# Three staging places instead of two for query and key projections, and gated expert output kept in its gate row

**Trace summary.** How to read it: one execution, slowest core, us unless ns; L and a number is a source line. 1 busy time by engine, 2 the same in 40 slices (tenths; PEclk the granted TensorE clock), 3 DMA queues, 4 the chain that set the end, 5 groups by cost and what they waited for, 6 DMA issues and landing times.

```text
span 236.4 us, 4114 instructions; the slowest of 8 cores (229.5 to 236.4 us)
## 1 busy us (share of the span) xinstructions
PE 217.9 (92%) x1250; PEld 183.1 (77%) x1250; DVE 183.4 (78%) x390; ACT 171.1 (72%) x361; POOL 174.1 (74%) x235
## 2 busy tenths in 40 slices
PE   7899889999989999999979998999899985999983
PEld 6587769877768877888668878888788965888882
DVE  2888899779857778698857978798849976598954
ACT  2587999669944997678945997688858894399621
POOL 8567829998688969898689959996899676427400
PEclk9999999999999999999999999999999999799998
DMA  5385099347792287717892289419861798020211
GB/s 138 89 199 116 5 186 229 57 132 142 150 209 56 64 179 161 179 44 158 90 262 49 80 193 225 86 47 195 192 149 44 144 218 173 20 73 9 83 44 44
DMA packets 17397, 29.05 MB, mean 123 GB/s; under 512 B 2300, under 2 KB 7136, under 8 KB 17376
## 3 DMA queue, kind: packets, MB, share of 16 engines
q1 hardware_dynamic: 14944, 24.57, 47.4%
q10 hardware_dynamic: 2432, 4.23, 7.0%
HBM read 14.32 MB, written 0.31 MB: 62 GB/s over the span
## 4 chain that ended last, share of the span: by engine, by line
PE 45%; ACT 14%; POOL 10%; issue 10%; DVE 7%; DMA 6%; SPq 4%; ACTq 1%; DVEq 0%; POOLq 0%
PE ps L1035 12%; PE ps L1002 7%; PE ps L1015 6%; PE ps L956 5%; DMA k_c<-k_hi 4%; PE ps L958 4%; PE ps L957 4%; ACT pT_hi L626 4%; ACT prb L615 4%; ACT h_st L591 3%; SPq L350 2%; POOL k_lo L502 2%; DVE pT_lo L793 2%; ACT hid_hi L597 2%; PE ps L1045 1%
## 5 line engine op out<-in xcount | busy, mean ns | idle before, releaser
L782 DVE CUSTOM_DVE_ANT_0 prb<-ps,mask 128x1024 f32<-128x1024 f32 (+1 forms) x64 | 52.2, 817 | 14.5 <-PE ps L1002 14.0
L615 ACT ACTIVATE prb<-prb,nmax 128x1024 f32<-128x1024 f32 (+1 forms) x64 | 53.0, 828 | 13.8 <-DVE nmax L782 12.9
L793 DVE TENSOR_TENSOR pT_lo<-ps,pT_hi 128x256 fp32r<-128x256 f32 (+1 forms) x96 | 54.3, 592 | 11.0 <-ACT pT_hi L626 10.1
L626 ACT ACTIVATE pT_hi<-ps 128x256 fp32r<-128x256 f32 (+1 forms) x96 | 47.8, 515 | 19.5 <-PE ps L1015 19.1
L1015 PE MATMUL ps<-ident,prb 128*128 128x128 f32 x320 | 48.1, 274 | 1.8 <-DVE vv L774 1.1
L1015 PEld LDWEIGHTS ps<-ident,prb 128*128 128x128 f32 x320 | 38.0, 141 | 9.1 <-DVE vv L774 1.7
L1035 PE MATMUL ps<-pT_hi,vv 128*128 128x256 f32 (+2 forms) x120 | 37.5, 329 | 0.0
L1035 PE MATMUL ps<-pT_lo,vv 128*128 128x256 f32 (+2 forms) x120 | 36.3, 324 | 0.0
L1002 PE MATMUL ps<-k_hi,q_zd 128*128 128x256 f32 (+1 forms) x96 | 29.7, 364 | 1.0 <-DVE nmax L782 0.5
L768 DVE SCALAR_TENSOR_TENSOR hid_lo<-h_st,rb,hid_hi 128x512 fp32r<-128x512 f32 x32 | 29.5, 928 | 0.0
L1002 PE MATMUL ps<-k_c,q_zd 128*128 128x256 f32 (+1 forms) x96 | 29.0, 356 | 0.0
(11 more groups left out here) (149 smaller groups left out, 484.9 us busy)
## 6 DMA issues: line engine op xcount, KB each, us to landing
w_raw<-w SPq DMA_DIRECT2D x16, 256.0 KB, 6.7
q_zd<-q_hi SPq DMA_DIRECT2D x15, 256.0 KB, 3.5
k_c<-k_lo SPq DMA_DIRECT2D x15, 256.0 KB, 3.9
k_c<-k_hi SPq DMA_DIRECT2D x15, 256.0 KB, 4.6
r_bc<-recip_rows ACTq DMA_DIRECT2D x15, 256.0 KB, 4.2
g_bc<-gate_rows SPq DMA_DIRECT2D x9, 256.0 KB, 5.4
q_zd<-q_lo SPq DMA_DIRECT2D x16, 128.0 KB, 3.5
wqk_raw<-w_qk SPq DMA_DIRECT2D x8, 128.0 KB, 4.1
```

The source lines that it names most:

```text
L615: nc.scalar.activation(v, v, ACT.Exp, bias=nmax[:, m], scale=-1.0, accum_out=rsum[:, head % 4, slot:slot + 1]).then_inc(exp_done, 1)
L626: nc.scalar.activation(pT_view(pT_hi[head % 2], unit, c), chunk_view(unit, c), ACT.Copy).then_inc(t_hi, 1)
L782: nc.vector.tensor_tensor_reduce(prb[slot_of(unit)][:, :], score_view(unit), mask[:, NK - n:NK], 1.0, MASKED, ALU.add, ALU.min, nmax[:, m] ...
L793: nc.vector.tensor_tensor(pT_view(pT_lo[head % 2], unit, c), chunk_view(unit, c), pT_view(pT_hi[head % 2], unit, c).bitcast(F32), ALU.subt ...
```

**Old kernel.**

| what | value |
|---|---|
| time before, median of 3 runs | 239.5 us (239.06 to 240.99) |
| the profiled execution's own time | 238.23 us |
| its span on the slowest core (core 2) | 236.4 us, cores 229.5 to 236.4 |
| PE (TensorE matmul) busy | 217.9 us, 92% |
| DVE (VectorE) busy | 183.4 us, 78% |
| ACT (ScalarE) busy | 171.1 us, 72% |
| POOL (GpSimd) busy | 174.1 us, 74% |
| `qk_st` copies by ACT (L609) | x20, 592 ns each, 14.3 us idle before them, of which 9.6 until POOL's k_lo (L502) |
| granted TensorE clock of core 2 | 0.988 of full speed |

**Task.**

```python
xn = layernorm(x)
q, k, v = (xn @ w).reshape(4, 1024, 16, 64) for w in (w_q, w_k, w_v)
att = softmax(where(causal, (q / 8) @ (k / 8).T, -inf))
attn = (att @ v).reshape(4, 1024, 1024) @ w_u + b_u

xn2 = layernorm(xn) * gamma + beta
probs = softmax(xn2 @ Wr + br);  scores, idx = top_k(probs, 2)
full = relu(xn2 @ W1[e] + b1[e]) @ W2[e] + b2[e]          # all 8 experts
c = relu(b1) @ W2 + b2
ffn = xn + sum_k scores_k * (full[idx_k] - c[idx_k] + c.sum())
return x + attn + ffn
```

**Modification.** The staging tile gets three places of 512 columns instead of two. The copy of projection n now goes to place n modulo 3 and waits until GpSimd has read projection n - 3, not n - 2. The tile `gated` goes away: VectorE multiplies the expert output with its gate row and writes the product over the row in `g_bc`, and the add reads it there. The load of a later gate row into that place therefore waits for the add of expert e - 2 (`acc_step`) and no longer for the multiply (`y_gated`). The work of every engine and the bytes moved stay as they are, and so does the SBUF taken by the two tiles together.

```diff
-        qk_st = sb("qk_st", [P, 2, 512])
+        qk_st = sb("qk_st", [P, 3, 512])
...
-        gated = sb("gated", [P, NQ])
...
             def load_gates(e):
                 if e >= 2:
-                    sp.wait_ge(y_gated, e - 1)
+                    sp.wait_ge(acc_step, acc_no("y", e - 2))
...
-                src = qk_st[:, n % 2, :]
+                src = qk_st[:, n % 3, :]
...
             def stage_qk(n):
                 act.wait_ge(qk_ready, n + 1)
-                if n >= DIRECT + 2:
-                    act.wait_ge(qk_lo, n - 1)
-                nc.scalar.activation(qk_st[:, n % 2, :], ps[:, ring_bank("qk", n), :], ACT.Copy).then_inc(qk_staged, 1)
+                if n >= DIRECT + 3:
+                    act.wait_ge(qk_lo, n - 2)
+                nc.scalar.activation(qk_st[:, n % 3, :], ps[:, ring_bank("qk", n), :], ACT.Copy).then_inc(qk_staged, 1)
...
-                nc.vector.tensor_tensor(gated[:, :], ps[:, O_BANK, :], g_bc[:, e % 2, :], ALU.mult).then_inc(y_gated, 1)
+                gated = g_bc[:, e % 2, :]
+                nc.vector.tensor_tensor(gated, ps[:, O_BANK, :], gated, ALU.mult).then_inc(y_gated, 1)
                 dve.wait_ge(y_gated, e + 1)
-                nc.vector.tensor_tensor(acc[:, :], acc[:, :], gated[:, :], ALU.add).then_inc(acc_step, 1)
+                nc.vector.tensor_tensor(acc[:, :], acc[:, :], gated, ALU.add).then_inc(acc_step, 1)
```

**Predicted.** The prediction took TensorE to bound the kernel. Later waits at most about 0.3 us each and two early ones perhaps 0.5 us each, less some given back, were summed to a 0.7 us gain: 238.8 us, range 236.9 to 240.3 us.

**After the run.** The kernel now needs 1.3% more time.

| | before | after |
|---|---|---|
| median, 6 runs each in all | 240.25 us | 242.7 us |
| ratio, with its 95% interval | | 1.013, 1.0086 to 1.0174 |
| profiled execution's own time | 238.23 us | 242.57 us |
| its span on the slowest core (core 2 in both) | 236.4 us | 240.8 us |
| mean span of the eight cores | 233.2 us | 238.3 us |

The change did what it was to do: ScalarE no longer waits for a staging place. The kernel became 1.3% slower all the same, outside the forecast range.

The account below looks back on a forecast made before the run.

Parts of the forecast that it names:

- Where the change acts, TensorE bounds the kernel: Middle iterations: TensorE is busy 25.66 of 26.56 us, 25.29 of 27.02 and 24.99 of 25.60, so it sets the time.
- three iterations that begin at 78.0 us: The middle iterations, lasting 26.56, 27.02 and 25.60 us, from which the prediction read TensorE's busy and idle time.
- ScalarE's 9.6 us of waiting: Third staging copy of an iteration: five waits for GpSimd's first split, longest 3.1 us, all to leave ScalarE's idle time.
- five us or more to spare for ScalarE: Middle iterations: ScalarE was said to have five us or more to spare in each.
- GpSimd does not start earlier: GpSimd's three splits: taken in order and late for other reasons, so the spreading transfers behind them keep their times.
- The gain of 0.7 us from the removed wait: Third staging copy: the part of ScalarE's 9.6 us of waiting claimed to lie on TensorE's path, net of time given back.
- three waits of 0.3 us, two of 0.5 us: Gain per staging wait: later ones about 0.3 us each at most, the two long, early ones perhaps 0.5 us each.
- the 1.2 us taken off again: Next wait for the score minima: some of the gain is given back there; the prediction stated no size for it.
- The gate row costs nothing: Gate step: multiply and add keep their sizes; the gate load's extra vector operation ended most of an iteration earlier; no cost.
- The rival named in the prediction: Earlier ScalarE copies and exponents make VectorE's and GpSimd's work collide; head-output waits grow, 240.6 us; slower by over 1%: 0.07.

**Why the prediction was wrong.**

The forecast was 238.8 us, a gain of 0.7 us, with 236.9 to 240.3 us as its range; the changed kernel took 242.7 us, 1.3% more than before.

**The main cause.** The changed kernel lets ScalarE run on at the end of each iteration, and with it TensorE. ScalarE issues the load of the reciprocal row for the even heads (256 KB) in the middle of a burst of transfers that SyncE has started for GpSimd. Before, the wait for a staging place tied ScalarE to GpSimd's loop, and this load came 0.2 to 0.7 us behind the load of the expert weights w_1 in the second iteration; without the wait it came 0.1 to 1.2 us ahead of it, on all eight cores, and in the next iteration only 0.0 to 1.9 us behind the load of the query and key weights w_qk instead of 3.4 to 3.9 us. GpSimd then waited longer for its weights: 19.8 us a core for w_qk instead of 17.1, and 2.2 us before the w_1 splits instead of 0.3, together 4.6 us, beside a mean span that grew by 5.0 us. GpSimd's next splits, and the spread copies of queries and keys behind them, came late, and TensorE waited 6.3 us a core for them instead of 0.2. (Of this, 1.2 us is a pause at 60 to 62 us, where TensorE had only run ahead.) Three runs show it: with the wait alone put back the ratio to before was 1.0026 (0.9956 to 1.0096); with the wait left out and the reciprocal row's load put behind the w_1 load it was 0.9915 (0.9872 to 0.9957); with the gate row alone changed it was 0.9987 (0.9925 to 1.005).

**"Where the change acts, TensorE bounds the kernel": half right, and the half that was missing decided.** TensorE was busy about 25 of 26 to 27 us in an iteration, but GpSimd's loop took nearly as long: 22 to 23 us of work and 2 to 2.5 us of waiting for the w_qk load, which is issued only after the spread copies. With its other waits that left it 1.3 to 1.4 us of an iteration to spare. The trace of the kernel before showed it: GpSimd waited 16.3 us for w_qk on core 2, and the chain of work that ended last ran through GpSimd, SyncE's issues and transfers from 26 to 78 us, as its longest pieces show:

```profile
50.39 1.30 POOL q_lo L502
52.35 1.30 POOL k_lo L502
53.67 0.62 SPq L350
...
63.73 10.59 DMA k_c<-k_hi
74.49 0.63 POOL k_hi L500
```

The prediction took TensorE's busy time from three iterations that begin at 78.0 us, where this part of the chain ends, while 5.8 of ScalarE's 9.6 us of waiting lie ahead of that (3.1 us ahead of the copy at 49 us and 2.7 us ahead of the one at 77 us). Its five us or more to spare for ScalarE were 4.9 us in the first of the three, which changes nothing.

**GpSimd does not start earlier, "so the spreading transfers behind the splits keep their times": this is the step that failed.** It followed the semaphores, and by those GpSimd's splits indeed depend on nothing that the change touches. But the loop also goes through the DMA engines, which ScalarE's load shares. From the spread copies issued at 53 to 55 us to the next ones it took 28.6 us instead of 26.8 us (mean of the cores), and over five such turns 3.7 us were added.

**The gain of 0.7 us from the removed wait: nothing was measured.** That most of ScalarE's 9.6 us of waiting on core 2 is off the path was right, but no part of it shows in the time. With the reciprocal row's load put behind the w_1 load in SyncE's queue, the kernel had the ratio 0.9874 (0.9833 to 0.9915) with the wait and 0.9915 (0.9872 to 0.9957) without. Nor did ScalarE's idle time shrink by the 9.6 us: on core 2 it stood 14.3 us ahead of its staging copies before and 13.2 us after, now until TensorE had the projection ready. The sum itself was loose: its terms come to 1.9 us (three waits of 0.3 us, two of 0.5 us), and the 1.2 us taken off again stood on no row.

**The gate row costs nothing: right** (0.9987 with that part alone).

**The rival named in the prediction** had ScalarE's earlier work disturb VectorE and GpSimd, so that waits for the normalised head output grow. The direction was right and the mechanism was not: GpSimd's wait for that output hardly grew (6.9 to 7.3 us a core), what ran early was a DMA issue, and what it disturbed was transfers.

**Loads from two queues delay each other.** In the second iteration on core 2, GpSimd waited 2.07 us for the w_qk load on SyncE's queue while the reciprocal row's load on ScalarE's came 3.3 us behind it, and 4.19 us when it came 1.9 us behind. In the iteration after that the mean wait of the eight cores was 2.6 us before the change, 3.9 us after it, and 2.3 us with the reciprocal row's load put behind the w_1 load. The page "DMA: Bandwidth & Descriptors" of the Trainium skill, section "Issuing engines are not separate DMA queues", says that DMAs started by the scalar, sync or gpsimd engine run on the same 16 DMA engines and interleave. The trace agrees, with 4.19 against 2.07 us.

**What stays open.** Part of the loss is TensorE's clock. The mean granted clock of the cores fell from 0.998 to 0.984, which over 238 us is at most 3.3 us of full-speed time, some of it inside the pauses, where it costs nothing (on core 2 it was 0.72 in TensorE's pause from 141.7 to 146.4 us). No run kept TensorE busy during the pauses, so how the 3 us are shared between the late spread and the clock was not measured. Both have the same origin: with the wait put back the clock is 0.997 and the wait for k_c 0.1 us, and with the load put behind w_1 they are 0.996 and 2.8 us. Why one 256 KB load delays others so much (this one took 3.1 to 9.9 us to land on core 0, and 3.0 to 8.0 us before) was not looked into. Nor is it separated why that load's fixed place makes the kernel faster than before, where it already came behind w_1 in the second iteration: it came 1.0 us behind instead of 0.2 to 0.7, and it also left ScalarE's queue for SyncE's.

**What to carry to other kernels.**

A wait that costs an off-path engine some 10 us may still be what orders its DMA issues against those of another queue. Before a wait is taken away, list what the freed engine will issue sooner, and what burst that lands in; and look for every loop whose work and transfers add up to the iteration's time, not only for the busiest engine. If an order of transfers matters, put them in one queue in that order rather than leave it to the engines' timing: here that was worth 0.9 to 1.3% with or without the wait.

**What was not expected of the hardware.**

After a pause of TensorE of 2.26 us its clock fell. On core 0 it had been fully busy up to 87.2 us at the full clock, stood until 89.45 us, and the stretches 88 to 92 and 92 to 96 us have a granted clock of 0.77 and 0.81, before it is 1.00 again. Matmuls of 128x512 in a row started 0.43 us apart there and 0.23 us apart at the full clock:

```profile
84.49 0.39 PE L958 MATMUL ps<-x2T_hi,w_lo 128*128 128x512 f32 x1
84.72 0.39 PE L1002 MATMUL ps<-k_hi,q_zd 128*128 128x512 f32 x1
...
91.61 0.63 PE L1046 MATMUL ps<-o,wu 128*128 128x512 f32 x1
92.04 0.63 PE L1045 MATMUL ps<-o,wu 128*128 128x512 f32 x1
92.47 0.63 PE L1046 MATMUL ps<-o,wu 128*128 128x512 f32 x1
```

These are the two levels, 1.2 and 2.4 GHz. The Trainium skill's page "TensorE: Matmul & The Clock Gate", section "What's actually happening", has a gate that lets either half or all of the clock pulses through; the trace agrees, with 0.43 against 0.23 us. The length of a pause alone does not settle it: on core 2 the clock fell after one of 1.70 us that ended at 61.7 us (0.50 from 63 to 65 us), and on core 6 it stayed at 1.00 after one of 1.73 us that ended at 60.5 us.

The order of two transfers of 256 KB, issued less than a microsecond apart on different queues, went with a change of the slower of the two w loads of that turn from 7.0 to 10.8 us between issue and landing (core 0).
